# Behind the last scan, expert tiles are added to the output as full rows in one chain

### What does this kernel compute?

```python
xn = _layernorm(x)
u, v = split(xn @ in_proj_w.T + in_proj_b)
delta = softplus(u @ delta_proj_w.T); A = -exp(a_log)
Bmat = (u @ b_proj_w.T + b_proj_b)
h = exp(delta * A) * h + (delta * silu(conv(u))) * Bmat   # step by step, 16 states a channel
attn = einsum(h, c_param) * silu(v)
shared = swiglu(xn @ w_shared_in) @ w_shared_out
top_val, top_idx = top_k(softmax(xn @ w_gate + gate_bias), 2)   # 8 experts
hid = swiglu(xn @ w1_shared)
routed = sum over e of wdense[:, e] * (hid @ w2[e])
out = x + attn + shared + routed
```

### What was edited?

Tiles 45 to 70 are added as the others are: one indirect DMA of full rows of 1024 floats, issued after both halves have been scaled, counted on one semaphore. The entries of the plan, the list of what an add waits for and the wait of the evictions follow from the key.

```diff
--- before.py
+++ after.py
@@ -295,9 +295,7 @@
             free = on_act(a, ("xe", c))
         else:
             free = on_act(a, ("em",) + args)
-            if c >= E_IN:
-                on_pool(a + 1, ("eadd",) + args)
-            elif args[1] == 1:
+            if args[1] == 1:
                 on_pool(a + 1, ("eadd", c, -1))
         free_at.append(free)
         k += 1
@@ -547,7 +545,7 @@
 
 def eadd_done(e, hh):
 
-    return ADD_DONE[("eadd", e, hh if e >= E_IN else -1)]
+    return ADD_DONE[("eadd", e, -1)]
 
 
 def tile_order(s):
```

### Where does the old version spend its time?

How to read it: one execution, slowest core, us unless ns; L and a number is a source line. 1 busy time by engine, 2 the same in 40 slices (tenths; PEclk the granted TensorE clock), 3 DMA queues, 4 the chain that set the end, 5 groups by cost and what they waited for, 6 DMA issues and landing times.

```text
span 2105.3 us, 37048 instructions; the slowest of 8 cores (2061.8 to 2105.3 us)
## 1 busy us (share of the span) xinstructions
PE 1630.9 (77%) x8410; PEld 709.4 (34%) x8410; DVE 1635.5 (78%) x1836; ACT 1266.2 (60%) x2120; POOL 1629.1 (77%) x1487
## 2 busy tenths in 40 slices
PE   3536887898779888887889668977798878667665
PEld 1212333343333333343434223423343333323232
DVE  2349799899989899999999989898798889890000
ACT  3645657467746766786677546766477656553332
POOL 3468888698868797879778766898688978885775
PEclk9859899899799999999999979989899899888897
DMA  8978967767786877564745447768867698747877
GB/s 205 176 155 170 219 149 197 194 172 188 161 203 171 203 186 236 171 198 136 259 155 172 145 152 226 175 131 199 226 154 175 149 229 222 164 81 143 150 116 128
DMA packets 183877, 370.58 MB, mean 176 GB/s; under 512 B 29225, under 2 KB 47785, under 8 KB 182377
## 3 DMA queue, kind: packets, MB, share of 16 engines
q1 hardware_dynamic: 118464, 240.66, 37.1%
q0 software_dynamic: 53296, 113.91, 31.5%
q10 hardware_dynamic: 11904, 13.63, 1.9%
HBM read 438.62 MB, written 119.34 MB: 265 GB/s over the span
## 4 chain that ended last, share of the span: by engine, by line
issue 22%; PE 20%; DMA 17%; DVE 17%; POOL 14%; ACT 6%; DVEq 1%; another core or an unknown queue 1%; SPq 0%; POOLq 0%; ACTq 0%
DVE h L1135 12%; POOL dbu L1443 8%; PE pG L1610 7%; DMA ring<-wsb 5%; PE pG L1740 4%; DMA out<-ost 3%; PE pG L1711 2%; PE pG L1701 2%; DMA out<-xtok,xf 2%; ACT pA L942 2%; PE pG L1677 2%; DMA xtok<-lst,ridx 2%; DMA w1s<-w2b,xf 1%; DMA xtok<-x 1%; DMA ost<-x 1%
## 5 line engine op out<-in xcount | busy, mean ns | idle before, releaser
L1443 POOL TENSOR_TENSOR dbu<-rep,brep 128x512 bf16<-128x512 bf16 x960 | 1122.4, 1217 | 211.6 <-DVE h L1135 200.7
L1135 DVE TENSOR_TENSOR_SCAN h<-pA,state,dbu 128x512 bf16<-128x512 f32 x768 | 946.1, 1266 | 65.0 <-POOL dbu L1443 41.2
L942 ACT ACTIVATE pA<-rep,acol 128x512 f32<-128x512 bf16 x1024 | 701.9, 689 | 454.2 <-DVE h L1135 434.5
L1610 PE MATMUL pG<-xnT,ring 128*128 128x512 bf16 x1536 | 394.8, 407 | 82.5 <-DMA ring<-wsb 59.3
L1740 PE MATMUL pG<-w1s,xn 128*128 128x512 bf16 x1136 | 303.4, 423 | 104.1 <-DMA w1s<-w2b,xf 57.8
L1135 DVE TENSOR_TENSOR_SCAN h<-pA,dbu 128x512 bf16<-128x512 f32 x256 | 301.3, 1206 | 39.6 <-ACT pA L942 27.7
L1610 PEld LDWEIGHTS pG<-xnT,ring 128*128 128x128 bf16 x1536 | 150.0, 103 | 286.9 <-issue 152.3
L953 ACT ACTIVATE tt<-pG 128x512 f32<-128x512 f32 x256 | 148.8, 583 | 96.0 <-PE pG L1616 58.1
L1740 PEld LDWEIGHTS pG<-w1s,xn 128*128 128x128 bf16 x1136 | 114.5, 106 | 268.4 <-issue 178.1
L1603 PE MATMUL pY<-h,csel 128*32 128x512 bf16 x1024 | 107.9, 411 | 123.9 <-DVE h L1135 119.2
L1094 ACT ACTIVATE xtok<-pG,xf 128x512 f32<-128x512 f32 x142 | 96.6, 682 | 170.4 <-PE pG L1740 106.7
(11 more groups left out here) (143 smaller groups left out, 1781.8 us busy)
## 6 DMA issues: line engine op xcount, KB each, us to landing
rep<-dud SPq DMA_DIRECT2D x256, 256.0 KB
ring<-wsb SPq DMA_DIRECT2D x256, 256.0 KB
brep<-bd SPq DMA_DIRECT2D x64, 512.0 KB
xtok<-x SPq DMA_DIRECT2D x32, 512.0 KB
w2b<-w POOLq DMA_DIRECT2D x32, 512.0 KB
ost<-x SPq DMA_DIRECT2D x40, 256.0 KB
out<-ost SPq DMA_DIRECT2D x40, 256.0 KB, 5.7
wsb<-wst POOLq DMA_DIRECT2D x32, 256.0 KB, 16.2
```

Source lines behind the costliest of these rows:

```text
L942: sc.activation(pA[:, k % R_DA, :], rep[:, rr % R_REP, 0, :], AF.Exp, scale=acol[:, col:col + 1]).then_inc(S.s_exp, 1)
L1135: v.tensor_tensor_scan(h[:, k % R_H, :], pA[:, k % R_DA, :], dbu[:, k % R_DB, :], 0.0 if c % 4 == 0 else state[:, si:si + 1], ALU.mult, AL ...
L1443: g.tensor_tensor(dbu[:, k % R_DB, :], rep[:, rr % R_REP, 1, :], brep[:, n % 2, ng, :], ALU.mult).then_inc(S.s_dbu, 1)
L1610: ins = t.matmul(bank, lhs[:, 128 * kc:128 * (kc + 1)], xnT[:, c % 2, :, kc, :], start=(kc == 0), stop=(kc == 7))
```

### What were the times without the change?

| | before |
|---|---|
| median of 3 runs | 2106.51 us (2092.53 to 2144.46) |
| profiled execution | 2106.97 us |
| its span, slowest core (6) | 2105.3 us |
| spans of the 8 cores | 2061.8 to 2105.3 us |
| TensorE busy | 1630.9 us (77%) |
| VectorE busy | 1635.5 us (78%) |
| ScalarE busy | 1266.2 us (60%) |
| GpSimd busy | 1629.1 us (77%) |
| full-row adds, L1570 | 45, mean 1622 ns each on GpSimd |
| half-row adds, L1574 | 52, mean 1573 ns each on GpSimd, first at 1914.6 us |

### What happened to the run time?

New time over old: 1.0073, so slower.

| | before | after |
|---|---|---|
| median of 20 runs each | 2111.57 us | 2125.19 us |
| lowest of 20 | 2092.34 us | 2108.41 us |
| ratio after / before, 95% interval | | 1.0073, 1.0050 to 1.0095 |
| behind the last scan, mean of 8 cores | 209.1 us | 223.8 us |
| the same, lowest and highest core | 201.6 to 218.4 us | 221.0 to 227.3 us |

A forecast was written before the change was run, and what follows sets the result against it. GpSimd's queue bounds the stretch behind the last scan before the change, the single chain of adds after it. About 20 undisturbed tiles at +0.35 us give +7 us, less some 4 at stalls: +3 us, 2109 us, range 2085 to 2133.

The forecast's parts named there:

- GpSimd's queue was the limit before: Behind the last scan, GpSimd issues two half-row adds and two gathers back to back, 6.43 us a tile on core 2.
- The saving of 1.9 us a tile is lost to the chain: Behind the last scan, one add fewer leaves GpSimd 4.55 us a tile, but each add must await the previous row's landing.
- The pace of the chain, 6.8 us a tile: Behind the last scan, full rows land in 6.3 us, next issue 0.5 us later: 6.8 us a tile against 6.43.
- The stalls give some 4 us back: Behind the last scan, waits for weights, matmuls and adds remain; the new chain absorbs some 4 us of them.
- TensorE is not the limit: Behind the last scan, a tile's 16 matmuls on TensorE take 3.6 to 5.4 us and don't set the pace.
- The route to 2138 us: Strongest way to slower: full rows land in 7.1 us, 0.5 behind, 7.6 us a tile, +1.2 over 26 tiles; no separate chance.

### Why was the prediction right in its direction and short in its size?

The forecast was 2109 us, 3 us more than the 2106.5 known then, with a range of 2085 to 2133. Measured were 2125.19 us against 2111.57, a ratio of 1.0073, so about +15 us; 5 of the 16 us between forecast and measurement lie in the time of the kernel before. +3 us in a range from 21 us faster to 27 us slower says little of the direction; the mechanism is what can be judged.

**Main cause.** Behind the last scan, 26 expert tiles are added to the output, and an add may start only when the one before in its chain has landed. With full rows in one chain that takes about 6.5 us from issue to landing and 0.8 to the next issue, 7.3 to 7.4 us a tile at the median, where GpSimd before issued a tile's four DMAs in 6.3 to 6.4 us with two chains overlapped. When every second tile's add went to another tensor in its own chain, with nothing else changed, the stage behind the scans fell from 223.8 to 176.0 us and the kernel took 2064.3 us (ratio 0.979 to the kernel before). With one chain kept and half the bytes in each add, the landing was 1.5 us shorter and so was the pace. The full row alone, in two chains, would be a gain; the single chain turns it into a loss.

**GpSimd's queue was the limit before: right, between the stalls.** It issued back to back, and 1.3 us less a tile (23 row gathers left out, with their reads) shortened the stage from 209.1 to 195.5 us.

**The saving of 1.9 us a tile is lost to the chain: right.** GpSimd now waits 66.3 us for adds in the stage, 22.8 before (core 6). Leaving out the same 23 gathers shortened the stage of the changed kernel by 6.5 us, half as much, and moved its time from a ratio of 1.0073 to 1.0065, within the intervals of both.

**The pace of the chain, 6.8 us a tile: this step failed in its size.** It was put as 6.3 us to land and 0.5 us to the next issue, +0.35 us a tile against 6.43. Measured medians are 7.27 to 7.43 us, mean 7.35. The landing was 6.5 us, 0.2 more than estimated, and the gap 0.8 to 0.9, 0.3 to 0.4 more; no row stood behind the 0.5. From the first add of tile 45 to that of tile 70 there are 25 steps. The 20 shortest, the undisturbed ones, grew from 127.4 to 145.5 us (mean of 8 cores): 0.9 us a tile, 18 us where the prediction had 7. The gap could have been read before, at the end of core 6, from the chain that ended last:

```profile
2088.72 4.89 DMA out<-xtok,xf
2094.36 4.52 DMA out<-xtok,xf
```

The half issued at 2088.72 landed at 2093.61, and the next that waited for it began at 2094.36, a gap of 0.75 us.

**The stalls give some 4 us back: right.** The five longest steps, which hold the stalls, shrank from 49.4 to 46.0 us (mean of 8 cores), as the slower chain hides part of the waits for weights. 18 - 3 = 15 us, which is what the stage grew by; what lies ahead of the first add and behind the last changed by less than 1 us each and cancels. (The split depends on the count: with the median pace put to all 25 steps it is 24.5 less 9.8 us, with the same sum.)

**TensorE is not the limit: right, from a reading too narrow.** A tile's 16 matmuls were put at 3.6 to 5.4 us. Most take 3.6, but behind a long wait for weights they take longer. Before the change, core 6:

```profile
2079.90 6.08 PE L1740 MATMUL pG<-w1s,xn 128*128 128x512 bf16 x16 [9.42 <-DMA w1s<-w2b,xf]
```

The granted clock was 0.50 from 2079 to 2083 us, the lower of its two levels (1.2 of 2.4 GHz), after 9.42 us in which TensorE had stood still. In the changed kernel such tiles don't set the pace: on core 6 no matmul stands in the chain that ended last from 1900 to 2094 us.

**The route to 2138 us, full rows landing in 7.1 us as among the scans and 0.5 us behind it, 7.6 us a tile: half of it happened.** The landing behind the scans took 6.5 us and not 7.1, but with the longer gap the pace of 7.35 us is nearer to this route than to the 6.8 forecast, and 2125 us lies about halfway between 2109 and 2138.

The Trainium skill (DMA: Bandwidth & Descriptors, "Anatomy of one DMA — SWDGE (gpsimd) path") gives about 2.0 us fixed and bytes / 436 GB/s for a DMA issued by GpSimd, and lays the fixed part mostly to the completion. For the 512 KB of a full-row add that would be an estimate of 3.2 us, and for a half 2.6. The traces differ in size: 6.5 and 5.0 us here at the median, counted from the start of an issue that itself takes 1.6 us, for DMAs that add. They agree in kind: doubling the bytes adds only 1.5 us, so by a straight line through the two about 3.5 us (5.0 - 1.5, an estimate) don't depend on the bytes, and one chain pays those for each add with nothing overlapped.

The same page of the Trainium skill ("Rules for kernel authors") says that an accumulating DMA loses writes to the same bytes that land between its read and its write, and that one is to wait for the earlier DMA's semaphore. So the chain can't be dropped while two tiles may hold the same token; no run here tried it without the wait.

### What carries over to other kernels?

Two DMAs in two chains overlap their landings; merged into one chain, the pace here was the whole time from issue to landing plus the gap to the next issue, whatever GpSimd saved. Before merging, set that sum (7.3 us here) against the present pace of the stage (6.4 us), and read both terms from the trace at the place where the DMAs will stand. If fewer issues are wanted, keep two chains: full rows in two independent chains ran at 4.7 us a tile between stalls, 5.8 with them. Independent means that no two of them touch the same bytes; here that took a second tensor, and what it costs to sum it into the output was not tried. And look at what stands behind a waiting issue in the same queue: with the half rows tied into one chain, the gather of weights stuck behind the waiting add, and this loop through TensorE set the pace more often than the adds did (about 8.9 us a tile).

### What was not expected of the hardware?

The gap behind a landing depends on who waits. In the changed kernel ScalarE began its eviction 0.08 us after an add had landed, GpSimd its next indirect DMA 0.79 us after the same landing at 1996.32. The timeline of ScalarE with the change, core 6:

```profile
1996.40 1.27 ACT L1092 ACTIVATE xtok<-pG,xf 128x512 f32<-128x512 f32 x2 [4.70 <-DMA out<-xtok,xf]
```

A full-row add of 512 KB landed in 6.5 us where a half of 256 KB took 5.0, in a single chain each: the second 256 KB cost 1.5 us, so the two landings of a pair are far from adding up.
